# Row maxima by full products, a split wait for the two spreads, and layer-norm statistics taken two tiles at a time

## The chip, the core and the metric

The kernel runs on one core of one Trainium2 chip. The metric is the device time of one execution in microseconds (us), for a batch of 16 graphs. The engines named below are PE (TensorE, matrix products), DVE (VectorE), ACT (ScalarE), POOL (GpSimd) and SP (which only starts transfers here). Each runs its own list of instructions in order, and they meet through semaphores.

## The reference

`x` is (16, 512, 256) and `adj` is a 512 x 512 mask of zeros and ones. Four graph layers follow one another, each added to its input and normalised over the last axis:

```
x = layernorm(x + L0(x, adj))   # graph attention, 1 head of 128, slope 0.2, output beside h
x = layernorm(x + L1(x, adj))   # attention with 8 heads of 32, masked softmax over scores
x = layernorm(x + L2(x, adj))   # deg * (x Wi + b) + adj @ (x Wj)
x = layernorm(x + L3(x, adj))   # 4 graph attentions + 1 over their join, elu, feed-forward, layernorm
```

A graph attention has e = leaky(f_i + g_j), masked, softmax over j, times the values. In L1 the softmax needs a maximum for each row and head. Any value close to the maximum does, since it only shifts the exponent.

## The kernel before, in words

One graph has 512 nodes, held as T = 4 tiles of 128 rows (partitions). All weights stay in SBUF. Each graph's work is cut into six streams (pre, mid, second, back, att, tail), and each stream into phases. The string `TURNS` is an order of 148 phases written out by hand, and every engine walks through this same order and does its own part of each phase. `AHEAD` says which graph a stream works on in one walk: pre is two graphs ahead, mid and second are one ahead, back and att are at the current one, and tail is one behind. So one walk ("a pass") mixes four graphs, and the kernel is some 16 passes with a ramp at both ends. The eight PSUM banks are handed out to the products by the same order. `free` gives the wait for the previous user of a bank, `product_of` the wait for a product of PE, `moved` the wait for its read-out.

The places that matter here, with lines of the kernel before:

- **Rounded layout of the scores' maxima.** `row_maxima` (DVE, L1127) takes, for each head group g (2), tile t (4) and head hh (4), a masked maximum over 512 scores into one column of `max_c`. `max_to_rows` (PE, L638) lays these columns out as rows: 16 products, each with a left side of 128 x 32 (one column repeated 32 times) and `ident` on the right. They are float32, and each stands in the trace as two instructions. ACT then writes `max_rows` (L852), which the score products read (L684).
- **The spreads.** `mask_rows` (DVE, L1094 to L1109) computes for graph attention idx (0 to 5) a maximum and then a chain of small steps: z_max, m_max, top_f, low_f, low_f_hi, low_f_lo. `spread_f` (PE, L585) spreads top_f over one bank (4 products) and low_f_hi, low_f_lo over another (8 products). Both wait for low_f_lo. ACT then takes exponentials of both (L869, L873), DVE the larger of the two (`larger`, L1115), POOL cuts it by the mask (`cut`, L488), and PE multiplies with it (`attend`, L611).
- **Statistics.** There are five norms for each graph: n = 0, 1, 2 (semaphores and tiles "a"), 3 and 4 ("b"). `norm_stats` (DVE) does 4 bn_stats (L1065), 4 bn_aggr (L1069), and adds eps (L1071). POOL takes the root (`root`, L476) and DVE applies it (L1076, or L1313 and L1319 for n = 3). The sums ahead of them come in two halves of two tiles, j = 0 and 1: a00 and a01 (L1155, n = 0), w0 and w1 (L1204, n = 1), am0 and am1 (L1236, n = 2), e0 and e1 (L1304, n = 3). All four bn_stats stand behind both halves, in a phase of their own (stats0 to stats4). For n = 3 that phase belongs to the tail stream and so comes one pass later, behind the first two phases of back.

The end of a pass and the start of the next, in the order of `TURNS`: am0, a3(4, 0..3), am1, fb0, ht(4, 0), stats2, ht(4, 1), ab0 0, norm2, f0, f1, ab0 1, ab0 2, e0, ab0 3, e1; then x3, stats3, a00, a01, stats0, norm3, fg, wh, norm0, wh, x1. Phase "ab0 j" is `larger` and `cut` for tile j of idx 0, whose result the products a00 and a01 need.

Of the kernel before, what the change touches and what calls it, by code (L numbers as in the profile page):

```python
# [5 lines left out]
P = 128  # L6
# [72 lines left out]
def gat_mix_program(nc, x, x_t, adj, adj_t, w0, a0, wq_t, bq, wk_t, bk, wv_t, bv, wo_t, bo, w2_t, b2, wh, ah, wout,  # L79
# [13 lines left out]
    with ExitStack() as ctx:  # L93
# [46 lines left out]
        max_c = sb("max_c", [P, G1, T, HG])  # L140
        max_rows = sb("max_rows", [P, G1, N], F32R)
# [133 lines left out]
        def bank(key):  # L275
            return banks[place[key]]
# [84 lines left out]
        READY = 12  # L361
# [83 lines left out]
        def _(pool):  # L445
# [10 lines left out]
            pool.memset(neg_half[:], -0.5).then_inc(ready, 1)  # L456
            pool.memset(ones[:], 1.0).then_inc(ready, 1)
# [84 lines left out]
        def _(pe):  # L542
# [52 lines left out]
            def spread_f(b, idx):  # L595
                s = stream_and_slope(idx)[0]
                for key, columns in ((("top", idx), [top_f[:, idx, :]]),
                                     (("low", idx), [low_f_hi[:, idx, :], low_f_lo[:, idx, :]])):
                    for count in highest(b, *free(b, key), sig.value("low_f_lo_" + s, idx)):
                        pe.wait_ge(*count)  # L600
                    spread(bank(key), columns).then_inc(filled(key), 1)
# [30 lines left out]
            def max_to_rows(b, g):  # L632
                key = ("mr", g)
                for count in highest(b, *free(b, key), *[moved(("mx", g, t, hh)) for t in range(T) for hh in range(HG)]):
                    pe.wait_ge(*count)
                for t in range(T):
                    for hh in range(HG):
                        last = pe.matmul(bank(key)[hh * D1:(hh + 1) * D1, t * P:(t + 1) * P],  # L638
                                         max_c[:, g, t, hh:hh + 1].to_broadcast([P, D1]), ident[:], start=True, stop=True)
# [339 lines left out]
        def _(dve):  # L979
# [83 lines left out]
            def norm_stats(b, n, s, src):  # L1063
                for t in range(T):
                    dve.bn_stats(stats[s][:, t, :], src[:, t, :]).then_inc(sig.raised("stats_" + s, (n, t)), 1)  # L1065
                for t in range(T):
# [55 lines left out]
            def row_maxima(b, g, t, p):  # L1122
                for hh in heads_of("mx", p):
# [4 lines left out]
                                             ALU.add, ALU.max, max_c[:, g, t, hh:hh + 1]).then_inc(emptied(key), 1)  # L1128

# [11 lines left out]
            def mid_stream(b):  # L1141
                for j in range(2):
# [10 lines left out]
                    for i in range(2):  # L1153
# [3 lines left out]
                           .then_inc(emptied(key) if i else sig.raised("y0", 1 + j), 1)  # L1157
                yield "stats0"
                for count in highest(b, moved("a00"), moved("a01")):
                    dve.wait_ge(*count)  # L1160
                norm_stats(b, 0, "a", xa)
# [36 lines left out]
                for j in range(2):  # L1198
# [5 lines left out]
                    dve.tensor_tensor(two(xa, j), bank2(key), two(xa, j), ALU.add).then_inc(emptied(key), 1)  # L1204
                yield "stats1"
                for count in highest(b, moved("w0"), moved("w1")):
                    dve.wait_ge(*count)
                norm_stats(b, 1, "a", xa)
# [20 lines left out]
                for j in range(2):  # L1229
# [6 lines left out]
                    dve.tensor_tensor(two(sums3, j), bank2(key), two(sums3, j), ALU.add).then_inc(emptied(key), 1)  # L1236
                yield "stats2"
                for count in highest(b, moved("am0"), moved("am1")):
                    dve.wait_ge(*count)
                norm_stats(b, 2, "a", sums3)  # L1240
# [33 lines left out]
            def att_stream(b):  # L1274
# [24 lines left out]
                for j in range(2):  # L1299
# [4 lines left out]
                    dve.tensor_tensor(two(h_sb, j), bank2(key), two(h_sb, j), ALU.add).then_inc(emptied(key), 1)  # L1304

            def tail_stream(b):
                yield "stats3"
                for count in highest(b, moved("e0"), moved("e1")):
                    dve.wait_ge(*count)
                norm_stats(b, 3, "b", h_sb)  # L1310
# [11 lines left out]
                dve.wait_ge(*after(b, sig.value("y4", T - 1)))  # L1322
                norm_stats(b, 4, "b", h_sb)
# [43 lines left out]
```

## Time and profile before

| | us |
|---|---|
| median of 3 runs | 3035.15 (3034.45 to 3036.41) |
| the profiled execution's own time | 3030.52 |
| its span, first to last instruction | 3028.7 |
| busy: PE, DVE, ACT, POOL | 2717.7, 2071.9, 1223.2, 824.3 |
| mean granted clock of PE | 0.941 of full speed |
| PE waiting for POOL's cut masks (L611 for L488) | 66.8 + 26.6 |
| PE waiting for norm 0 or 1 (L564 for L1076) | 37.2 |
| PE waiting for low_f_lo (L585 for L1109) | 29.5 |

The page has a row of busy shares, the span in 40 slices, and the chain of work that ended last. PE is 58% of that chain and DVE 23%. The trace can also be asked for the instructions of an engine in order of time. There a row is start, duration, engine, line, operation and tiles, and a bracket gives the idle time before it and what ended it. A pass in the middle recurs almost to the tenth of a microsecond, so one pass (about 1400 to 1581 us) stands for the others.

### The profile page before, as it was taken

The numbers are of one execution on the slowest core, as the hardware profiler recorded it, in microseconds if no ns is written. First come the engines' busy times: TensorE is split into PE (matmuls) and PEld (weight loads), VectorE is DVE, ScalarE is ACT, GpSimd is POOL, SyncE is SP. The second block draws the span as 40 slices with busy tenths as digits, with TensorE's granted clock in tenths as the row PEclk, the third lists the DMA queues.
The fourth block names the chain that finished last, engine by engine and source line by source line (L and its number), as shares of the span: only waits on it lengthen the run. The fifth ranks groups of instructions, "written<-read, shape, count | busy, mean of one in ns | idle before, by whom it ended". The sixth has DMA issues, their size and how long they took to land.

```text
span 3028.7 us, 47655 instructions
## 1 busy us (share of the span) xinstructions
PE 2717.7 (90%) x17668; PEld 2020.4 (67%) x17668; DVE 2071.9 (68%) x5503; ACT 1223.2 (40%) x2273; POOL 824.3 (27%) x640
## 2 busy tenths in 40 slices
PE   5789899898989989899898989989899998989976
PEld 3376767667676766767677676776767667676664
DVE  5675875848677585876858677584866858577463
ACT  1234353443524344353443524434353434435341
POOL 1031322213232231422313232231422323132231
PEclk7789999998999989999998999989999998999987
DMA  4000000000000000000000000000000000000000
GB/s 134 1 15 1 22 1 15 8 8 15 1 15 8 15 8 1 22 1 15 8 8 15 1 15 8 15 8 1 22 1 15 8 15 8 1 8 8 1 8 7
DMA packets 29763, 36.74 MB, mean 12 GB/s; under 512 B 2272, under 2 KB 23648, under 8 KB 29536
## 3 DMA queue, kind: packets, MB, share of 16 engines
q1 hardware_dynamic: 29536, 33.69, 3.5%
q8 instruction: 145, 2.38, 0.3%
q14 instruction: 82, 0.67, 0.1%
HBM read 25.30 MB, written 8.39 MB: 11 GB/s over the span
## 4 chain that ended last, share of the span: by engine, by line
PE 58%; DVE 23%; issue 8%; ACT 6%; POOL 4%; DMA 0%; DVEq 0%; SPq 0%; POOLq 0%; ACTq 0%
PE bank L611 13%; PE bank L570 9%; PE bank L814 7%; DVE bank L1127 5%; PE bank L697 4%; PE bank L585 4%; PE bank L703 4%; PE bank L564 4%; PE bank L687 3%; PE bank L680 3%; POOL exp_b L488 3%; DVE picked L1094 2%; PE bank L823 2%; DVE o_t L1171 2%; PE bank L741 2%
## 5 line engine op out<-in xcount | busy, mean ns | idle before, releaser
L488 POOL TENSOR_TENSOR exp_b<-exp_b,edge_t 128x512 int32<-128x512 int32 x320 | 455.1, 1437 | 1075.4 <-DVE exp_b L1115 1075.4
L611 PE MATMUL bank<-vals_b,exp_b 128*128 128x257 f32 x2560 | 659.4, 403 | 78.1 <-POOL exp_b L488 66.8
L611 PEld LDWEIGHTS bank<-vals_b,exp_b 128*128 128x128 f32 x2560 | 481.0, 197 | 233.9 <-POOL exp_b L488 117.6
L957 ACT ACTIVATE h_sb<-bank,rden_g_b 128x256 f32<-128x256 f32 x320 | 151.6, 474 | 692.7 <-DVE rden_g_b L1286 692.6
L1127 DVE CUSTOM_DVE_ANT_0 bank<-bank,edge_bias 128x512 f32<-128x512 f32 x512 | 338.9, 720 | 17.1 <-PE bank L629 16.5
L1115 DVE TENSOR_TENSOR exp_b<-exp_b,low_b 128x512 f32<-128x512 f32 x320 | 271.7, 870 | 93.1 <-ACT low_b L873 91.1
L1094 DVE CUSTOM_DVE_ANT_0 picked<-bank,edge_bias 128x512 bf16<-128x512 f32 x384 | 241.4, 683 | 108.2 <-PE bank L585 108.2
L905 ACT ACTIVATE exp_a<-bank 128x512 f32<-128x512 f32 x512 | 263.9, 608 | 96.1 <-PE bank L687 96.1
L852 ACT ACTIVATE vals_b<-bank 128x512 f32<-128x512 f32 (+1 forms) x192 | 100.9, 537 | 480.4 <-PE bank L814 280.7
L476 POOL TENSOR_TENSOR rstd_a<-var_eps_a,neg_half 128x4 f32<-128x4 f32 x48 | 51.2, 1067 | 779.4 <-DVE var_eps_a L1071 779.4
L814 PE MATMUL bank<-wo_sb,ht_all 128*128 128x259 f32 x1024 | 233.6, 383 | 0.8 <-ACT ht_all L852 0.8
L1278 DVE TENSOR_SCALAR h_sb<-h_sb 128x256 f32<-128x256 f32 x320 | 104.3, 326 | 173.2 <-ACT h_sb L957 173.2
L814 PEld LDWEIGHTS bank<-wo_sb,ht_all 128*128 128x128 f32 x1024 | 192.8, 189 | 42.9 <-issue 13.6
L869 ACT ACTIVATE exp_b<-bank,fg_b 128x512 f32<-128x512 f32 x256 | 179.3, 700 | 47.9 <-PE bank L585 46.6
L873 ACT ACTIVATE low_b<-bank,fg_b 128x512 f32<-128x512 f32 x256 | 179.3, 700 | 5.7 <-DVE exp_b L1115 5.7
L1171 DVE RECIPROCAL o_t<-bank 128x512 f32<-128x512 f32 x32 | 107.4, 3358 | 99.7 <-PE bank L703 99.7
L570 PE MATMUL bank<-wh_hi,xu_hi 128*128 128x256 f32 x512 | 164.9, 322 | 2.2 <-DVE max_c L1127 1.2
L1281 DVE SCALAR_TENSOR_TENSOR h_sb<-bank,rden_g_b,h_sb 128x256 f32<-128x256 f32 x320 | 154.8, 484 | 11.3
L570 PE MATMUL bank<-wh_lo,xu_hi 128*128 128x256 f32 x512 | 152.9, 299 | 0.0
L570 PE MATMUL bank<-wh_hi,xu_lo 128*128 128x256 f32 x512 | 152.3, 297 | 0.0
L697 PE MATMUL bank<-exp_a,vals_a 128*32 128x512 f32 x1024 | 137.2, 607 | 12.0 <-issue 9.9
L680 PE MATMUL bank<-qk 32*128 32x512 f32 x1536 | 126.9, 431 | 13.0 <-DVE max_c L1127 5.9
(185 smaller groups left out, 5408.4 us busy)
## 6 DMA issues: line engine op xcount, KB each, us to landing
x_t<-in_x_t SPq DMA_DIRECT2D x16, 512.0 KB, 3.5
xa<-in_x SPq DMA_DIRECT2D x16, 512.0 KB, 3.7
out<-h_sb SPq DMA_DIRECT2D x16, 512.0 KB, 2.9
exp_b<-in_adj SPq DMA_DIRECT2D x1, 1024.0 KB, 7.4
edge_t<-in_adj_t SPq DMA_DIRECT2D x1, 1024.0 KB, 9.6
wo_sb<-in_L_gnn_W_out SPq DMA_DIRECT2D x1, 1024.0 KB, 8.4
ht_all<-in_L_gnn_W_heads SPq DMA_DIRECT2D x2, 512.0 KB, 7.4
ht_all<-in_L_gnn_a_heads SPq DMA_DIRECT2D x4, 256.0 KB, 7.2
```

Source lines behind the costliest of these rows:

```text
L488: pool.tensor_tensor(high_exp(idx, j).bitcast(I32), high_exp(idx, j).bitcast(I32), edge_t[:, j, :], ALU.mult)\
L570: last = pe.matmul(dst, lhs[a](k), rhs[z](k), start=k == 0 and i == 0, stop=k == ks - 1 and i == 2)
L611: last = pe.matmul(bank(key)[:, i * width:(i + 1) * width], high_exp(idx, c)[:, t * P:(t + 1) * P], vals[:, c, 0:width], start=c == 0, sto ...
L680: pe.matmul(bank(("st", g, t, hh))[:], qk_of[g][k_part][at, t * P:(t + 1) * P], qk_of[g][q_part][at, :], start=i == 0, stop=False)
L697: last = pe.matmul(bank(("o", g))[at, :], vals_a[:, t, h * D1:(h + 1) * D1], exp1(g, t, hh), start=t == 0, stop=t == T - 1)
L814: last = pe.matmul(bank(key)[:, 0:F + 3], ht_all[:, c, t * P:(t + 1) * P], wo3_sb[:, c, :], start=c == 0, stop=c == H3 * KF - 1)
L869: act.activation(high_exp(idx, j), bank(("top", idx))[:], ACT.Exp, bias=f_and_g(idx)[1][:, j:j + 1])\
L873: act.activation(low_exp(idx, j), bank(("low", idx))[:], ACT.Exp, bias=f_and_g(idx)[2][:, j:j + 1])\
L905: act.activation(exp1(g, t, hh), bank(key)[:], ACT.Exp, scale=SCALE1).then_inc(emptied(key), 1)
L1094: dve.tensor_tensor_reduce(picked[:, t % 2, :], bank(key)[:], edge_bias[:, t, :], 1.0, START_MAX, ALU.add, ALU.max, r["g_max"][:, t:t + 1] ...
L1115: dve.tensor_tensor(high_exp(idx, j), high_exp(idx, j), low_exp(idx, j), ALU.max)\
L1127: dve.tensor_tensor_reduce(bank(key)[:], bank(key)[:], edge_bias[:, t, :], 1.0, START_MAX, ALU.add, ALU.max, max_c[:, g, t, hh:hh + 1]).th ...
```

## The change

Four edits:

1. `max_cols`, a float32r tile of 4 x 128 columns, is zeroed at the start. When the last maximum of a group g is taken, DVE copies `max_c[:, g]` into every 32nd column of it, behind a wait for all 16 maxima and for PE's previous use of `max_cols`. `max_to_rows` then is 4 products with a 128 x 128 left side and `ident_r`, and waits for that copy. A row of the result holds its value only in the first of each 32 partitions, and the score product reads it with `first_row_r`, which picks that one.
2. `spread_f` lets the products of top_f wait for top_f alone.
3. The bn_stats of two tiles stand right behind the sum of these two tiles (behind a wait for that sum), for n = 0, 1, 2 and 3; the wait for both halves goes.
4. For n = 4 the four bn_stats keep their place, in two pairs, each behind its own two tiles.

```diff
+        max_cols = sb("max_cols", [P, T, P], F32R)
-        READY = 12
+        READY = 13
+            pool.memset(max_cols[:].bitcast(F32), 0.0).then_inc(ready, 1)
 def spread_f(b, idx):
-                for key, columns in ((("top", idx), [top_f[:, idx, :]]),
-                                     (("low", idx), [low_f_hi[:, idx, :], low_f_lo[:, idx, :]])):
-                    for count in highest(b, *free(b, key), sig.value("low_f_lo_" + s, idx)):
+                for key, columns, made_by in ((("top", idx), [top_f[:, idx, :]], "top_f_"),
+                                              (("low", idx), [low_f_hi[:, idx, :], low_f_lo[:, idx, :]], "low_f_lo_")):
+                    for count in highest(b, *free(b, key), sig.value(made_by + s, idx)):
 def max_to_rows(b, g):
-                for count in highest(b, *free(b, key), *[moved(("mx", g, t, hh)) for t in range(T) for hh in range(HG)]):
+                for count in highest(b, *free(b, key), sig.value("max_cols", g)):
-                    for hh in range(HG):
-                        last = pe.matmul(bank(key)[hh * D1:(hh + 1) * D1, t * P:(t + 1) * P],
-                                         max_c[:, g, t, hh:hh + 1].to_broadcast([P, D1]), ident[:], start=True, stop=True)
+                    last = pe.matmul(bank(key)[:, t * P:(t + 1) * P], max_cols[:, t, :], ident_r[:], start=True, stop=True)
-            def norm_stats(b, n, s, src):
-                for t in range(T):
+            def tile_stats(b, n, s, src, j):
+                for t in (2 * j, 2 * j + 1):
                     dve.bn_stats(stats[s][:, t, :], src[:, t, :]).then_inc(sig.raised("stats_" + s, (n, t)), 1)
+            def norm_stats(b, n, s):
 def row_maxima(b, g, t, p):
+                if t == T - 1 and HG - 1 in heads_of("mx", p):
+                    for count in highest(b, *[moved(("mx", g, t, hh)) for t in range(T) for hh in range(HG)],
+                                         product_of(("mr", 1 - g), 0 if g else -1)):
+                        dve.wait_ge(*count)
+                    dve.tensor_copy(max_cols[:].rearrange("p t (h c) -> p t h c", c=D1)[:, :, :, 0], max_c[:, g])\
+                       .then_inc(sig.raised("max_cols", g), 1)
 # behind the sum of a0{j}, and in the same way of w{j}, am{j}, e{j}:
+                    dve.wait_ge(*after(b, moved(key)))
+                    tile_stats(b, 0, "a", xa, j)
                 yield "stats0"
-                for count in highest(b, moved("a00"), moved("a01")):
-                    dve.wait_ge(*count)
-                norm_stats(b, 0, "a", xa)
+                norm_stats(b, 0, "a")
                 yield "stats4"
-                dve.wait_ge(*after(b, sig.value("y4", T - 1)))
-                norm_stats(b, 4, "b", h_sb)
+                for j in range(2):
+                    dve.wait_ge(*after(b, sig.value("y4", 2 * j + 1)))
+                    tile_stats(b, 4, "b", h_sb, j)
+                norm_stats(b, 4, "b")
```

## Rows read from the trace of the kernel before

**Rows 1.** Waits of PE in one pass, 1400 to 1581: total us, times, longest.
```profile
PE bank L564 <- DVE xa L1076: 1.9, 1, 1.9
...
PE bank L585 <- DVE low_f_lo L1109: 1.1, 1, 1.1
```
**Rows 2.** Instructions in order of time, the mask of idx 5 and its spread.
```profile
1401.18 0.16 DVE L1102 TENSOR_TENSOR top_f<-vals_b,m_max_b 128x4 fp32r<-128x4 f32 x1
...
1401.77 0.16 DVE L1109 TENSOR_TENSOR low_f_lo<-low_f_b,low_f_hi 128x4 fp32r<-128x4 f32 x1
...
1402.08 0.63 PE L585 MATMUL bank<-ident_r,top_f 128*128 128x128 f32 x4 [1.08 <-DVE low_f_lo L1109]
1402.55 0.28 PE L585 MATMUL bank<-ident_r,low_f_hi 128*128 128x128 f32 x1
```
**Rows 3.** DVE in order of time, from the second half of ab0 to e1.
```profile
1429.84 1.64 DVE L1115 TENSOR_TENSOR exp_a<-exp_a 128x512 f32<-128x512 f32 x1 [0.26 <-ACT exp_a L873]
1431.40 0.68 DVE L1304 TENSOR_TENSOR h_sb<-bank,h_sb 128x512 f32<-128x512 f32 x1
1432.00 1.38 DVE L1115 TENSOR_TENSOR exp_a<-exp_a 128x512 f32<-128x512 f32 x1
```
**Rows 4.** POOL in order of time, the last two cuts of ab0.
```profile
1431.56 1.27 POOL L488 TENSOR_TENSOR exp_a<-exp_a,edge_t 128x512 int32<-128x512 int32 x1 [0.63 <-DVE exp_a L1115]
1433.46 1.26 POOL L488 TENSOR_TENSOR exp_a<-exp_a,edge_t 128x512 int32<-128x512 int32 x1 [0.63 <-DVE exp_a L1115]
```
**Rows 5.** DVE in order of time, the wait for a01.
```profile
1439.63 0.17 DVE L1151 RECIPROCAL rden_g_a<-bank 128x2 f32<-128x2 f32 x1 [1.28 <-PE bank L611]
```
**Rows 6.** PE in order of time: products a0, then x1.
```profile
1434.78 4.81 PE L611 MATMUL bank<-vals,exp_a 128*128 128x129 f32 x26 [1.40 <-POOL exp_a L488]
...
1448.53 2.21 PE L564 MATMUL bank<-ident,xa 128*128 128x128 f32 x8 [1.88 <-DVE xa L1076]
```
**Rows 7.** A line of the statistics: ns min/median/max in all passes.
```profile
L1065 DVE BATCH_NORM_STATS2 stats_b<-h_sb x128: 401/408/428, 351.3 to 3022.0; 128x6 f32<-128x256 f32 x128
```
**Rows 8.** DVE in order of time, behind the last maximum of group 0.
```profile
1484.15 1.29 DVE L1115 TENSOR_TENSOR exp_b<-exp_b,low_b 128x512 f32<-128x512 f32 x2
```
**Rows 9.** A small cast on DVE: ns min/median/max in all passes.
```profile
L1081 DVE CAST g_r<-fg_b x16: 175/1235/1245, 180.9 to 2884.6; 128x16 fp32r<-128x16 f32 x16
```
**Rows 10.** PE in order of time, the two layouts of maxima and what follows.
```profile
1485.62 1.08 PE L638 MATMUL bank<-ident,max_c 128*32 128x128 f32 x32
...
1526.28 1.06 PE L638 MATMUL bank<-ident,max_c 128*32 128x128 f32 x32
...
1530.77 0.97 PE L680 MATMUL bank<-qk 32*128 32x512 f32 x12 [0.15 <-DVE o_t L1174]
```
**Rows 11.** DVE in order of time, its longest idle time in the pass.
```profile
1519.23 0.69 DVE L1094 CUSTOM_DVE_ANT_0 picked<-bank,edge_bias 128x512 bf16<-128x512 f32 x1 [6.87 <-PE bank L585]
```
**Rows 12.** DVE and PE in order of time: am1, ht(4, 0), w1 and its statistics.
```profile
1420.12 0.69 DVE L1236 TENSOR_TENSOR sums<-bank,sums 128x512 f32<-128x512 f32 x1 [0.24 <-PE bank L762]
...
1421.21 1.06 PE L564 MATMUL bank<-ident,h_sb 128*128 128x128 f32 x8
...
1569.18 0.69 DVE L1204 TENSOR_TENSOR xa<-bank,xa 128x512 f32<-128x512 f32 x1 [4.47 <-PE bank L741]
1569.98 1.41 DVE L1065 BATCH_NORM_STATS2 stats_a<-xa 128x6 f32<-128x256 f32 x4
```
**Rows 13.** Stretches: us, busy (count) of PE, PEld, DVE, ACT, POOL; clock, DMA.
```profile
350.90:354.30 3.40, 3.29 (x30) 3.29 (x30) 3.33 (x14) 0.00 (x0) 1.03 (x2) 1.00 0.02 5
...
1434.80:1438.20 3.40, 3.40 (x17) 3.40 (x18) 3.33 (x14) 0.00 (x0) 1.09 (x1) 0.54 0.00 0
```
**Rows 14.** A line that runs once in a pass, three windows: when it started.
```profile
L1146 DVE TENSOR_TENSOR xa<-vals,xa x1: 684/684/684, 353.2 to 353.2; 128x512 f32<-128x512 f32 x1
L1146 DVE TENSOR_TENSOR xa<-vals,xa x1: 686/686/686, 532.5 to 532.5; 128x512 f32<-128x512 f32 x1
L1146 DVE TENSOR_TENSOR xa<-vals,xa x1: 683/683/683, 713.2 to 713.2; 128x512 f32<-128x512 f32 x1
```

More of the change, by code:

```diff
@@ L1204, in mid_stream @@
                     dve.tensor_tensor(two(xa, j), bank2(key), two(xa, j), ALU.add).then_inc(emptied(key), 1)
+                    dve.wait_ge(*after(b, moved(key)))
+                    tile_stats(b, 1, "a", xa, j)
                 yield "stats1"
-                for count in highest(b, moved("w0"), moved("w1")):
-                    dve.wait_ge(*count)
-                norm_stats(b, 1, "a", xa)
+                norm_stats(b, 1, "a")
                 yield "norm1"
@@ L1236, in mid_stream @@
                     dve.tensor_tensor(two(sums3, j), bank2(key), two(sums3, j), ALU.add).then_inc(emptied(key), 1)
+                    dve.wait_ge(*after(b, moved(key)))
+                    tile_stats(b, 2, "a", sums3, j)
                 yield "stats2"
-                for count in highest(b, moved("am0"), moved("am1")):
-                    dve.wait_ge(*count)
-                norm_stats(b, 2, "a", sums3)
+                norm_stats(b, 2, "a")
                 yield "norm2"
@@ L1304, in att_stream @@
                     dve.tensor_tensor(two(h_sb, j), bank2(key), two(h_sb, j), ALU.add).then_inc(emptied(key), 1)
+                    dve.wait_ge(*after(b, moved(key)))
+                    tile_stats(b, 3, "b", h_sb, j)
             def tail_stream(b):
                 yield "stats3"
-                for count in highest(b, moved("e0"), moved("e1")):
-                    dve.wait_ge(*count)
-                norm_stats(b, 3, "b", h_sb)
+                norm_stats(b, 3, "b")
                 yield "norm3"
```

## The prediction

> **What bounds the kernel now.** I read the page's busy shares first. PE is busy for 90% of the span and DVE for 68%, so neither is full and a pass is a relay. Then I read the waits of PE in one pass [rows 1], and then each engine in order of time around the places that the change touches. The reader is to see that the bound changes hands inside a pass of 180.8 us:
> - From 1401 to 1402.08 PE stands for 1.08 us until low_f_lo is there [rows 2]. The rest of this part (ACT's exponentials, POOL's cuts, the products a3) follows from that spread.
> - From 1429.84 DVE sets the pace: larger(0, 2), the sum e0, larger(0, 3) [rows 3]. Then come POOL's last cut [rows 4] and the products a0 [rows 6]. DVE waits 1.28 us for a01 [rows 5], and then PE waits 1.88 us for norm 0 [rows 6].
> - From 1467 to 1507 DVE runs almost without a gap (maxima, elu, larger), and PE has small gaps. From 1507.7 to 1577 PE runs without gaps, except for 0.15 us before the products of group 1, which wait for DVE's o_t [rows 10].
>
> Only an edit that lies on the engine that leads at its place is worth anything.
>
> **The spreads.** There are six a pass. At five of them no wait stands in front of PE's first product (in the waits of the pass the line has one entry, of 1.1 us [rows 1]), so they give nothing. At the sixth top_f is ready at 1401.34 and low_f_lo at 1401.93, and PE starts 0.15 us behind the latter [rows 2]. With the change the four products of top_f start at about 1401.49 and need 0.47 us (1402.08 to 1402.55 [rows 2]), so they end at 1401.96, before the low ones may start at 1402.08. The low ones start 0.47 us earlier than now. Everything up to the cuts follows them. Gain 0.47 us a pass, 16 times: **7.5 us**. Bounds: nothing, or the whole 1.08 us of the gap.
>
> **Statistics, the place that gains: a0.** Two of four bn_stats move into the 1.28 us in which DVE waits for a01 [rows 5]. Four take 1.41 us and one takes 0.41 [rows 7, 12], so one more costs 0.33 and two are worth 0.66. Norm 0 starts that much earlier, and PE was idle 1.88 us for it [rows 6].
>
> **Statistics, the place that costs: e0.** Two bn_stats now stand between the sum e0 and larger(0, 3). Their price is 0.66 plus the new wait for the sum, for which I take 0.11 (behind the sum that started at 1569.18 and took 0.69, the statistics began at 1569.98 [rows 12]). That would be 0.77 us on the path to a0. But larger(0, 3) takes 1.38 now because POOL's cut runs from 1431.56 to 1432.83 [rows 3, 4]. The same operation takes 1.29 us for two, 0.6 to 0.7 for one, while POOL is idle [rows 8]. The two bn_stats fill just that time (1432.19 to 1432.85), and this kind of instruction is never slowed (401 to 428 ns over all passes [rows 7]). larger(0, 3) then runs from 1432.85 to 1433.54 instead of ending at 1433.38. **Cost 0.15 us**; bounds 0 and 0.77. The Trainium skill (SBUF — State Buffer, "Who interferes with whom") says that a DVE instruction with two SBUF inputs and a POOL instruction that reads SBUF block each other, and that one with at most one SBUF input, outside the two-port modes, doesn't contend. The trace agrees [rows 3, 7]. Without that rule the cost would be 0.77, and the sum 10 us worse.
>
> **Statistics, the neutral places.** At w DVE waits 4.47 us between the halves [rows 12], and norm 1 is ready at 1574.4, while PE is busy to 1576.0 with the products before x2; nothing is late there now, so nothing is gained. At am0 the elu chain of a3(4) starts 0.77 later; 0.24 of this is idle time before am1, the statistics behind am1 lose 0.66, and the transposes of ht(4, 0) start at 1421.21 [rows 12] while the last elu ends at 1419.9. Nothing becomes late. At n = 4 nothing moves. The aggregations stay where they are.
>
> **Maxima, on PE.** 32 instructions in 1.0 us become 4, which take 0.47 like those of top_f [rows 2, 10]. The 0.55 us are worth something only where PE leads. At 1485.62 DVE leads, so nothing. At 1526.28 PE leads by a hair: the products at 1530.77 wait for o_t, whose reciprocal started at 1526.53, whatever the maxima do [rows 10]. So at most nothing again; PE would wait 0.7 us instead of 0.15.
>
> **Maxima, on DVE.** One copy of 16 columns for each group is new. Its nearest row is the cast of 16 columns, 0.175 us where POOL is idle and 1.235 where it isn't [rows 9]. With a wait in front and the slot behind I take **0.27 us** at group 0: POOL has no work between 1469.5 and 1484.92, and larger(1, 0) now starts at 1484.15 [rows 8]. This is in the stretch where DVE leads, so it is paid. At group 1 POOL is cutting and the copy may take the 1.2 us, but DVE idles 6.87 us soon after [rows 11], and what it feeds is needed 4 us later. Queued behind the waiting copy are larger(1, 0) to (1, 3) on DVE and POOL's cuts behind them; the wait for PE's previous use has long been met. Bounds for the copy: 0.1 and 1.2 us a pass. PE's new wait for max_cols ends at 1484.6, a microsecond before PE comes to it. The setup's memset lies under the first 14 us of transfers.
>
> **The sum by rows.** Spread -7.5. Norm 0: -0.66 in the 12 of 14 full passes in which DVE waits for a01 (below), -7.9. e0: +0.15 x 16 = +2.4. Copy: +0.27 x 16 = +4.3. At the very end the sums e0 and e1 stand alone and one pair of bn_stats falls into a gap of 1.04 us: -0.7. Together **-9.4 us**.
>
> **What the clock adds.** The products a0 run at the granted level 0.54 of full speed (1.2 GHz for most of the stretch) in 12 of 14 passes, as at 1434.8, and at full speed in two, as at 350.9 [rows 13]. PE had stood 1.40 us before it in both. The pass that follows 353.2 takes 179.3 us, the next one 180.7 [rows 14], and so do ten others (180.7 to 181.0). So the low level costs about 1.4 us a pass, by way of DVE's wait for a01. It keeps its place: the low stretches of one pass and the next lie 180.9 us apart. My reading is that passes settle where the low level hits a0, and that they recur with it. A pass that is 0.7 us shorter on its own cannot keep this beat and will meet it only sometimes. I take half of the 12 passes as freed: 6 x 1.4 = -8.4. This is an estimate from these rows, and the least certain term.
>
> Sum -17.8 us. The profiled execution took 3030.5, so 3012.7; the median of the runs is 4.6 above that execution, so I predict **3017 us**.
>
> **Rivals.**
> 1. The beat holds (chance 0.22). What a pass gains is given back to the clock: PE comes earlier to a stretch of low level that stays put, and passes still take 180.9. Ten passes within 0.3 us of each other speak for it. Only the end gains, giving 3034.
> 2. The sum is right and the clock gives nothing (0.17): passes lose 0.6 us each, and as many a0 products as before are at the low level: 3035.15 - 9.4 = 3026.
> 3. Slower (0.17): one more stretch at the low level in each pass. Such a stretch costs 1.4 us at a0. The 1.88 us of idle PE before x1, or the gaps before a3(0), get a new place against it, and the low level then falls on work that PE leads. It decides from 0.7 us a pass upwards, which is what the edits bring: (1.4 - 0.6) x 14 = +11, giving 3046.
> 4. An edit doesn't do what it says (in the others' ranges): bn_stats at e0 pay the full 0.77 (3027), or the copy is caught by POOL at group 0 for 1.2 us (3032).
>
> **How the numbers follow.** Main case 0.44, at 3017, own range 3007 to 3027. With rival 2 that makes 0.60 for faster by over 0.2% (6 us, about what a measurement can tell from no change), rival 1 gives 0.23 for the same, rival 3 and a bad rival 4 give 0.17 for slower. The range of 8 in 10 leaves out rival 3 and a little below: 3004 to 3038.
>
> **What would show it.** The wait of line L585 for low_f_lo falls from 1.08 to about 0.6 us a pass, and PE's idle time lies in front of the spread of top_f. DVE's wait for a01 holds two bn_stats. The wait of x1 for norm 0 falls from 1.88 to 1.3. larger(0, 3) takes 0.7 us, and a0 starts 0.15 later behind e0. The layout of maxima takes 0.5 us and the wait for o_t grows to 0.7. The copy takes 0.2 at group 0. L1146 recurs after 179 to 180.3 us with changing distance and more a0 products at full clock. If it still recurs after 180.9, rival 1 holds; if larger(0, 3) still takes 1.4 us or the copy over 1 us, the terms of e0 or the copy were wrong.

## The result

The changed kernel takes 3027.25 us (median of 15 runs, 3025.19 to 3030.54), the kernel before 3034.45 us in its 15 runs beside it (3030.23 to 3036.41). The ratio is 0.998, with a 95% interval of 0.9973 to 0.9987: 7.2 us less. The forecast was 17.8 us less (3017 us). The time lies in the range given, the sign is right, and the size is two fifths of the forecast.

The page of the changed kernel, its first lines:

```profile
span 3023.6 us, 45784 instructions
...
PE 2671.4 (88%) x16678; PEld 1986.2 (66%) x16772; DVE 2070.3 (68%) x5535; ACT 1224.0 (40%) x2273; POOL 825.6 (27%) x641
```

The span is 5.1 us shorter than before (3028.7). The line numbers move: the spreads are L588, the products a3 and a0 L614, the layout of maxima L640, bn_stats L1066, larger L1118, the copy L1137, the y0 sum that marks a pass L1156 (L1146 before).

**What the prediction asked to see.** First the spread, and the products a0 and x1, PE in order of time (columns: start us, length us, engine, line, operation, tiles; in brackets the idle time ahead and what ended it):

```profile
1400.30 0.63 PE L588 MATMUL bank<-ident_r,top_f 128*128 128x128 f32 x4 [0.46 <-DVE top_f L1105]
...
1433.28 3.17 PE L614 MATMUL bank<-vals,exp_a 128*128 128x129 f32 x26 [1.48 <-POOL exp_a L491]
...
1445.11 2.21 PE L567 MATMUL bank<-ident,xa 128*128 128x128 f32 x8 [3.15 <-DVE xa L1079]
```

The idle time now lies ahead of top_f and is 0.46 us instead of the 1.08 us ahead of the low columns [rows 2]. The 26 products of a0 take 3.17 us instead of 4.81 [rows 6]; their clock is the subject of a later paragraph. The wait of x1 has grown from 1.88 to 3.15 us, where 1.3 was expected: PE is through with a0 1.6 us sooner, and DVE is not that much sooner.

DVE and POOL in order of time, at e0, in the same pass:

```profile
1429.82 0.68 DVE L1314 TENSOR_TENSOR h_sb<-bank,h_sb 128x512 f32<-128x512 f32 x1
1430.53 0.75 DVE L1066 BATCH_NORM_STATS2 stats_b<-h_sb 128x6 f32<-128x256 f32 x2
1431.20 0.67 DVE L1118 TENSOR_TENSOR exp_a<-exp_a 128x512 f32<-128x512 f32 x1
...
1431.96 1.27 POOL L491 TENSOR_TENSOR exp_a<-exp_a,edge_t 128x512 int32<-128x512 int32 x1 [0.70 <-DVE exp_a L1118]
```

larger(0, 3) takes 0.67 us instead of 1.38 [rows 3]: the two bn_stats stand in the time of POOL's cut, as worked out. From the start of the sum e0 to the start of a0 it is 1429.82 to 1433.28, 3.46 us, against 1431.40 to 1434.78, 3.38 us, before [rows 3, 6]: a cost of 0.08 us (0.15 expected).

DVE in order of time, the two halves of norm 0:

```profile
1436.30 0.75 DVE L1066 BATCH_NORM_STATS2 stats_a<-xa 128x6 f32<-128x256 f32 x2
1436.97 0.15 DVE L1161 RECIPROCAL rden_g_a<-bank 128x2 f32<-128x2 f32 x1
...
1437.80 0.75 DVE L1066 BATCH_NORM_STATS2 stats_a<-xa 128x6 f32<-128x256 f32 x2
```

No idle time is left before the reciprocal of a01, where there was 1.28 us [rows 5].

The end of group 0's maxima, DVE in order of time, then all copies of the run, with their length in ns (min/median/max) and the idle time ahead of them:

```profile
1481.99 0.15 DVE L1130 DVE_READ_ACCUMULATOR2_ANT max_c<- 128x1 f32 x1
1482.54 0.18 DVE L1137 CAST max_cols<-max_c 128x16 fp32r<-128x16 f32 x1 [0.41 <-DVE max_c L1130]
1482.62 1.29 DVE L1118 TENSOR_TENSOR exp_b<-exp_b,low_b 128x512 f32<-128x512 f32 x2
...
L1137 DVE CAST max_cols<-max_c x32: 182/188/799, 70.4 to 2774.3; 128x16 fp32r<-128x16 f32 x32
...
  DVE max_c L1130: 12.5, 32
```

Here is the surprise. The copy takes 0.18 us as foreseen, but DVE stands still for 0.41 us ahead of it, though the last maximum that it waits for has ended. The last line says that the 32 copies had 12.5 us of such idle time ahead of them, 0.39 on the mean. larger(1, 0) starts 0.63 us after the last read of the accumulator began; in the kernel before both started at 1484.15 [rows 8]:

```profile
1484.15 0.14 DVE L1127 DVE_READ_ACCUMULATOR2_ANT max_c<- 128x1 f32 x1
```

PE's side of that edit is as forecast, PE in order of time:

```profile
1483.31 0.64 PE L640 MATMUL bank<-ident_r,max_cols 128*128 128x128 f32 x4
...
1529.31 0.97 PE L681 MATMUL bank<-qk 32*128 32x512 f32 x12 [0.58 <-DVE o_t L1184]
```

The layout is short, and PE waits 0.58 us for o_t instead of 0.15 [rows 10].

**Where the passes went.** When the y0 sum runs, in four passes in a row, and PE's granted clock in two stretches (columns as in [rows 13]), with the products a3(4) of two neighbouring passes:

```profile
L1156 DVE TENSOR_TENSOR xa<-vals,xa x1: 686/686/686, 1255.2 to 1255.2; 128x512 f32<-128x512 f32 x1
L1156 DVE TENSOR_TENSOR xa<-vals,xa x1: 686/686/686, 1434.9 to 1434.9; 128x512 f32<-128x512 f32 x1
L1156 DVE TENSOR_TENSOR xa<-vals,xa x1: 686/686/686, 1617.0 to 1617.0; 128x512 f32<-128x512 f32 x1
L1156 DVE TENSOR_TENSOR xa<-vals,xa x1: 686/686/686, 1796.6 to 1796.6; 128x512 f32<-128x512 f32 x1
```
```profile
1434.80:1438.20 3.40, 3.40 (x33) 3.40 (x32) 3.26 (x12) 0.00 (x0) 1.39 (x1) 1.00 0.02 5
1591.10:1594.50 3.40, 3.33 (x8) 2.69 (x9) 2.62 (x13) 0.47 (x1) 0.01 (x1) 0.54 0.03 10
```
```profile
1410.68 5.90 PE L614 MATMUL bank<-vals_b,exp_b 128*128 128x257 f32 x26 [0.53 <-POOL exp_b L491]
...
1591.16 7.59 PE L614 MATMUL bank<-vals_b,exp_b 128*128 128x257 f32 x26 [0.53 <-POOL exp_b L491]
```

Most passes take 179.7 and 182.1 us in turn. a0 runs at full clock (33 products in 3.4 us instead of 17 [rows 13]). But in the pass from 1434.9 to 1617.0 PE has the 0.54 level in a3(4), whose 26 products then take 7.59 us instead of 5.90. The stretch from the copy of fg to the first score product, with x1 and q0 in it, has more of the low level too. Here it is before, and then in two passes after (the third number from the end is the granted clock):

```profile
1445.50:1460.90 15.40, 12.76 (x70) 11.00 (x68) 13.64 (x39) 5.26 (x9) 6.07 (x6) 0.78 0.00 1
```
```profile
1442.20:1458.70 16.50, 12.84 (x60) 11.08 (x60) 13.70 (x39) 4.83 (x8) 6.64 (x6) 0.69 0.04 14
1262.60:1278.40 15.80, 13.15 (x70) 11.00 (x69) 13.48 (x38) 4.92 (x8) 6.77 (x6) 0.75 0.04 12
```

To see where each pass gains and loses, I divide the 13 passes between the y0 sum at 353.2 (before) or 350.2 (after) and that at 2703.0 or 2701.6 at ten events. fg is the bank with the f and g columns of L3, mx0 the score products of group 0 that the maxima are taken from, mi the first sum of layer L2, f the first product of L3's feed-forward. For max_rows and f the event is the load of the first product's weights. These are means of the distances, worked out from the start times of the instructions:

| from ... to | before, us | after, us | difference |
|---|---|---|---|
| y0 sum to DVE's copy of fg | 8.43 | 7.40 | -1.03 |
| to the first product mx0 | 15.39 | 15.93 | +0.54 |
| to the first product of max_rows | 31.71 | 32.41 | +0.70 |
| to the first reciprocal of o_t | 34.06 | 34.09 | +0.02 |
| to the sum w0 | 37.45 | 37.47 | +0.01 |
| to the first sum on sums (mi) | 22.38 | 21.94 | -0.45 |
| to the sum am0 | 7.88 | 7.88 | +0.01 |
| to the first product f | 9.60 | 10.39 | +0.79 |
| to the sum e0 | 8.33 | 8.34 | +0.01 |
| to the next y0 sum | 5.53 | 5.04 | -0.49 |
| the pass | 180.76 | 180.87 | +0.11 |

The steady passes have gained nothing. The span's 5.1 us were gained ahead of them (2.9, by the start of the y0 sum at 350.2 instead of 353.2) and behind the last y0 sum (3.7), and 1.5 were lost in the 13 passes: 2.9 - 1.5 + 3.7. In the ledger three gains stand against three losses: the spread (-0.45), the place at e0 and e1 (-0.49), a0 at full clock (-1.03) on one side; on the other the copy with its wait (+0.70), the low level in x1 and q0 (+0.54) and in a3(4) (+0.79).

### The profile page after: what moved, and what is told of

It reads as the page before. It is cut to its first block, busy times and chain, and to the rows that moved or that the text cites. A ratio compares the mean times of both kernels' runs of the same rounds, so it can differ in the third digit from the quotient of the medians.

```text
span 3023.6 us, 45784 instructions
## 1 busy us (share of the span) xinstructions
PE 2671.4 (88%) x16678; PEld 1986.2 (66%) x16772; DVE 2070.3 (68%) x5535; ACT 1224.0 (40%) x2273; POOL 825.6 (27%) x641
## 4 chain that ended last, share of the span: by engine, by line
PE 53%; DVE 27%; issue 9%; ACT 6%; POOL 4%; DMA 0%; DVEq 0%; another core or an unknown queue 0%; SPq 0%; POOLq 0%; ACTq 0%
PE bank L614 11%; PE bank L815 7%; PE bank L573 7%; DVE bank L1130 6%; PE bank L698 4%; PE bank L704 4%; PE bank L588 4%; PE bank L681 3%; POOL exp_b L491 3%; PE bank L567 3%; PE bank L688 3%; DVE picked L1097 2%; PE bank L824 2%; ACT h_sb L958 2%; PE bank L742 2%
## 5 line engine op out<-in xcount | busy, mean ns | idle before, releaser
L614 PE MATMUL bank<-vals_b,exp_b 128*128 128x257 f32 x2560 | 655.1, 401 | 91.2 <-POOL exp_b L491 72.5
L614 PEld LDWEIGHTS bank<-vals_b,exp_b 128*128 128x128 f32 x2560 | 477.3, 196 | 247.0 <-POOL exp_b L491 124.3
L1118 DVE TENSOR_TENSOR exp_b<-exp_b,low_b 128x512 f32<-128x512 f32 x320 | 259.9, 833 | 84.5 <-ACT low_b L874 84.2
L815 PEld LDWEIGHTS bank<-wo_sb,ht_all 128*128 128x128 f32 x1024 | 192.7, 189 | 43.0 <-issue 13.6
L698 PE MATMUL bank<-exp_a,vals_a 128*32 128x512 f32 x1024 | 137.2, 607 | 11.8 <-issue 9.9
L681 PE MATMUL bank<-qk 32*128 32x512 f32 x1536 | 126.7, 430 | 19.6 <-DVE o_t L1184 12.4
```

The costliest lines, as they stand in the source:

```text
L614: last = pe.matmul(bank(key)[:, i * width:(i + 1) * width], high_exp(idx, c)[:, t * P:(t + 1) * P], vals[:, c, 0:width], start=c == 0, sto ...
L681: pe.matmul(bank(("st", g, t, hh))[:], qk_of[g][k_part][at, t * P:(t + 1) * P], qk_of[g][q_part][at, :], start=i == 0, stop=False)
L698: last = pe.matmul(bank(("o", g))[at, :], vals_a[:, t, h * D1:(h + 1) * D1], exp1(g, t, hh), start=t == 0, stop=t == T - 1)
L815: last = pe.matmul(bank(key)[:, 0:F + 3], ht_all[:, c, t * P:(t + 1) * P], wo3_sb[:, c, :], start=c == 0, stop=c == H3 * KF - 1)
L1118: dve.tensor_tensor(high_exp(idx, j), high_exp(idx, j), low_exp(idx, j), ALU.max)\
```

## The experiments

Theory A is rival 1, the beat: passes keep 180.9 us because the clock gives back what they gain. Against it stood the view that each edit pays its own price. The other letters in the expectations name what is said beside them. All kernels were timed beside the kernel before, whose median was 3032.3 to 3035.3 us from one set of runs to the next; so a difference of two medians from different sets is uncertain by 2 or 3 us. "Mean pass" is that of the 13 passes above.

### One edit at a time

e1_rows_only is the kernel before with the maxima edit alone:

```diff
-                    for hh in range(HG):
-                        last = pe.matmul(bank(key)[hh * D1:(hh + 1) * D1, t * P:(t + 1) * P],
-                                         max_c[:, g, t, hh:hh + 1].to_broadcast([P, D1]), ident[:], start=True, stop=True)
+                    last = pe.matmul(bank(key)[:, t * P:(t + 1) * P], max_cols[:, t, :], ident_r[:], start=True, stop=True)
...
+                    for count in highest(b, *[moved(("mx", g, t, hh)) for t in range(T) for hh in range(HG)],
+                                         product_of(("mr", 1 - g), 0 if g else -1)):
+                        dve.wait_ge(*count)
+                    dve.tensor_copy(max_cols[:]...[:, :, :, 0], max_c[:, g])
```

> The kernel before with the maxima edit alone (max_cols, its copy on DVE, 4 full products). Theory A (the beat: PE's low clock level gives back or takes what the work changes, passes keep to 180.9 us on the mean): 3030 to 3036 us, mean pass 180.7 to 181.1. Rival B (times add up by the work on the leading engine): the copy and its wait take 0.63 us a pass where DVE leads (read from the changed kernel), so 3034 + 10 = 3044, mean pass 181.5.

Measured: 3044.5 us, ratio 1.0031 (1.002 to 1.0043), mean pass 181.5. It is slower by 11 us. By the ledger the stretch from mx0 to the product of max_rows grows by 0.63, with nothing of the other edits in it. The passes are not all longer: seven of the 13 take 180.8 to 181.0 us, as before, and five take 182.3 to 182.9. In the seven a0 runs at full clock, and a stretch between the score products (st, L681) and o_t has the low level instead. PE's clock in one of them, at a0 and there:

```profile
1624.20:1627.60 3.40, 3.40 (x31) 3.40 (x31) 3.33 (x14) 0.00 (x0) 1.08 (x1) 1.00 0.00 0
1694.60:1698.00 3.40, 3.40 (x20) 1.85 (x20) 3.36 (x11) 3.40 (x7) 1.17 (x1) 0.51 0.00 0
```

The stretch up to o_t grows by 0.76 on average, and in 12 of the 13 passes, the longer ones too. In a pass of 180.9 us, what a0 gives back (1.39, 7.25 against 8.64 in the first line of the ledger) is about what the copy (0.63) and the new low stretch (0.76) take.

e2_spread_only has the split wait alone:

```diff
-                    for count in highest(b, *free(b, key), sig.value("low_f_lo_" + s, idx)):
+                    for count in highest(b, *free(b, key), sig.value(made_by + s, idx)):
```

> The kernel before with the split wait of the spreads alone. Theory A: passes stay at 180.9 on the mean, 3032 to 3035 us. Rival B: 0.47 us a pass less, mean pass 180.4, 3027 us.

Measured: 3026.58 us (3017.01 to 3030.15), ratio 0.9974 (0.9964 to 0.9985): 6.9 us less beside a term of 7.5, the time that rival B gave. The stretch to mi is shorter by 0.44, as priced. But the mean pass of the profiled execution (3027.07 us) is 180.75, which is what theory A expects, and not 180.4: a3(4) takes 0.65 more and x1 with q0 0.29, and a0 gives back 0.54. Of the 3.4 us by which its span is shorter (3025.3), 3.0 lie behind the last y0 sum. So the time agrees with the term, and the steady passes don't show where it comes from.

e3_stats_only has the statistics alone:

```diff
-                for count in highest(b, moved("e0"), moved("e1")):
-                    dve.wait_ge(*count)
-                norm_stats(b, 3, "b", h_sb)
+                    dve.wait_ge(*after(b, moved(key)))
+                    tile_stats(b, 3, "b", h_sb, j)
...
+                norm_stats(b, 3, "b")
```

(and so at a0, w, am and n = 4)

> The kernel before with the statistics edit alone. Theory A: 180.9 on the mean, less 1 to 2 us at the ends, 3030 to 3034. Rival B: the changed kernel's shorter passes show e to the next y0 0.5 us shorter and the path to norm 0 shorter too, so at least 0.5 a pass, 3026 or less.

Measured: 3029.72 us, ratio 0.9989 (0.9979 to 0.9999), 3.7 us less, between the two expectations. The term was 5.5 without the clock (7.9 less 2.4). The mean pass is 180.88, as theory A has it, in a profiled execution of 3034.42 us, one of the slowest of the ten. From e0 to y0 it is 5.03 us instead of 5.53 in every pass; the low level in a3(4) (+0.89) takes it back. The stretches to w0, to mi and to am0 are as before (37.45, 22.38, 7.90 us), so at w and am the statistics neither gain nor cost.

e4_no_rows is the changed kernel without the maxima edit, thus the other two together.

```diff
-                for count in highest(b, *free(b, key), sig.value("max_cols", g)):
+                for count in highest(b, *free(b, key), *[moved(("mx", g, t, hh)) for t in range(T) for hh in range(HG)]):
```

> The changed kernel with the maxima edit undone (statistics and spreads stay). Theory A: still 180.9 on the mean unless the pass without any low level gets too short for the beat; 3024 to 3028. Rival B: 0.63 us a pass less than the changed kernel, mean pass 180.3, 3017.

Measured: 3017.33 us (3014.55 to 3017.78), ratio 0.9942 (0.9927 to 0.9957), mean pass 179.8. So the maxima edit costs 10 us in the changed kernel too (3027.25 less 3017.33; 9 if each is taken from the kernel before beside it), and without it the kernel takes the time that I had forecast with it. That agreement is luck: the forecast had the copy in it, and half of the clock's gain. The beat as a rule falls: mean passes of 181.5 and 179.8 are not 180.9. But two of the four kernels, e2 and e3, do keep 180.8 and 180.9, and single passes in e1 come out there by another sum. The two good edits gain 6.9 and 3.7 alone and 16.1 together, 5.5 more than their sum.

### What in the maxima edit costs

e8_copy_only is the kernel before with DVE's copy and its waits, and with PE's 32 instructions as they were. Nobody reads the copy.

```diff
+                    for count in highest(b, *[moved(("mx", g, t, hh)) for t in range(T) for hh in range(HG)],
+                                         product_of(("mr", 1 - g), 0 if g else -1)):
+                        dve.wait_ge(*count)
+                    dve.tensor_copy(max_cols[:]...[:, :, :, 0], max_c[:, g])
```

> The kernel before with DVE's copy into max_cols and its waits alone; PE keeps its 16 products for each group, so nothing reads the copy. Theory C (the maxima edit loses by what DVE waits and copies where it leads, 0.63 us a pass, and PE's shorter layout is worth nothing): like the maxima edit alone, 3042 to 3046. Rival (PE's 0.55 us at each of the two layouts do count): 3048 or more, that is slower than the edit alone by up to 8 us.

Measured: 3043.55 us, ratio 1.0038 (1.0023 to 1.0053), which can't be told from e1 (3044.5). The loss is all on DVE's side as far as the runs can tell; the shorter layout on PE is worth nothing that a run shows. All copies of this kernel, as above:

```profile
L1137 DVE CAST max_cols<-max_c x32: 181/186/791, 71.5 to 2784.5; 128x16 fp32r<-128x16 f32 x32
...
  DVE max_c L1130: 12.5, 32
```

In e7_after_two_waits DVE waits only for the last of the 16 maxima, since it takes them in order itself, and for PE. The other waits of the list go:

```diff
-                    for count in highest(b, *[moved(("mx", g, t, hh)) for t in range(T) for hh in range(HG)],
+                    for count in highest(b, moved(("mx", g, T - 1, HG - 1)),
                                          product_of(("mr", 1 - g), 0 if g else -1)):
```

> The changed kernel in which DVE waits ahead of the copy for the last maximum alone and for PE's previous use, not for all 16 maxima (the others are earlier in the same queue). If the 0.41 us of idle time ahead of the copy is the taking of some eight waits one behind another, it falls to about 0.1 and st0 comes 0.3 us earlier in the pass; if it is the way from the accumulator's read to the semaphore, it stays 0.4. Time: theory A 3024 to 3028, rival B 3022.

Measured: 3020.73 us (3018.93 to 3024.2), ratio 0.9959 (0.9944 to 0.9974), 6.5 us less than the changed kernel by the medians, 4.4 if each is taken from the kernel before beside it. DVE in order of time, and all copies of the run (no idle time stands under them any more):

```profile
1477.07 0.14 DVE L1130 DVE_READ_ACCUMULATOR2_ANT max_c<- 128x1 f32 x1
1477.25 0.18 DVE L1137 CAST max_cols<-max_c 128x16 fp32r<-128x16 f32 x1
1477.34 1.29 DVE L1118 TENSOR_TENSOR exp_b<-exp_b,low_b 128x512 f32<-128x512 f32 x2
...
L1137 DVE CAST max_cols<-max_c x32: 182/190/1096, 70.9 to 2765.6; 128x16 fp32r<-128x16 f32 x32
```

larger(1, 0) starts 0.27 us behind the start of the last read, where it was 0.63. The 0.41 us of idle time were the list of waits itself: the maxima lie in several banks, each with a semaphore of its own, and with the last maximum alone the gap is gone, so it wasn't the way from that maximum's read to its semaphore. That DVE takes the waits one after the other though all are met is how I read it. 0.36 us in 16 passes are 5.8 us. From mx0 to max_rows the most frequent length is 31.9 us before, 32.2 here and 32.6 in the changed kernel (worked out from the start times): 0.25 for the copy and 0.38 for the list. In time the copy that is left costs 3.4 us (3020.73 less e4's 3017.33), near the 4.3 of the forecast, but the intervals of e7 and e4 overlap.

e9_direct takes the copy away too: the reductions write their column straight into a max_cols for each group, and PE makes four full products.

```diff
-                                             ALU.add, ALU.max, max_c[:, g, t, hh:hh + 1])
+                                             ALU.add, ALU.max, max_cols[:, g, t, hh * D1:hh * D1 + 1])
```

> Statistics and spreads as changed; the reductions of the maxima write straight into every 32nd column of a max_cols for each group, without a copy, and PE waits for the 16 maxima as before and makes 4 full products. Theory C: like the kernel without the maxima edit, 3014 to 3019. Rival (PE's shorter layout counts): 3010 or less. If the strided target of the reduction costs DVE time, more than 3020.

Measured: 3013.64 us (3012.26 to 3017.14), ratio 0.9938 (0.9921 to 0.9954), just under theory C's 3014 to 3019. Beside e4's 0.9942 the intervals lie on each other: with or without the shorter layout, the time is the same. It is 13.6 us less than the changed kernel (11.8 by the kernels before beside them), and does all that its edits were to do.

### What the clock takes

e5_warm_before is the kernel before with products that nobody reads in PE's idle time: 11 ahead of a00, 24 ahead of x1, 6 ahead of q0.

```diff
+            def fill(dst, n):
+                for _ in range(n):
+                    pe.matmul(dst, ident_r[:], ident_r[:], start=True, stop=True)
...
+                if n == 1 and k == 0:
+                    fill(bank(key)[:, 0:P], 24)
```

> The kernel before with products that nobody reads in PE's idle time: 11 ahead of a00, 24 ahead of the transposes x1, 6 ahead of q0. If PE's low level comes from these idle times, it goes there, and passes lose the 1.4 us at a0 and more before the first maxima: 3005 to 3015, mean pass below 179.5. If the fill is itself late work, passes get longer, 3040. Its use is the comparison with the next one.

Measured: 3024.06 us (3019.91 to 3032.46), ratio 0.9972 (0.9963 to 0.9982), thus 8.2 us less for more work. That is short of the 3005 to 3015 that I expected: the low level goes only in part. Its passes take 178.4 us (in five of the 13) or 180 to 181.2, the longer ones with low stretches in a3(4), in x1 or ahead of o_t, and the mean granted clock rises from 0.941 to 0.960.

e6_warm_after is the changed kernel with the same fill (the edit as in e5).

> The changed kernel with the same fill. Theory A: with PE at full clock in both, the edits show their own worth: statistics and spreads less the copy, 0.47 + 0.5 - 0.63 = about 0.3 us a pass, so 4 to 8 us below the filled kernel before, each pass alike. Rival B says the same difference as without the fill, 7 us; what tells them apart is whether passes stop alternating (179.7 and 182.1).

Measured: 3011.34 us (3010.73 to 3011.64), ratio 0.9926 (0.991 to 0.9943): 15.9 us less than the changed kernel, and 12.7 less than e5, where 4 to 8 were expected by A and 7 by B. The passes still take two lengths in turn, 178.2 and 180.25; the longer ones have the low level in a3(4). So even with the idle times filled PE isn't at full clock throughout, and the 12.7 us aren't the edits' own worth.

e11_warm_no_rows is e4 with the fill.

> Statistics and spreads as changed, no maxima edit, with the fill of PE's idle time. The copy taken out of the filled changed kernel (3011): theory B (times add) gives 3011 - 10 = 3001, mean pass 178.5; if the clock gives it back, 3008 or more.

Measured: **2995.77 us** (2994.18 to 2998.68), ratio 0.9875 (0.986 to 0.9889), the best of all, 5 us below the 3001 of theory B. Mean pass 178.2, the shortest 177.3. PE in order of time, the fill (L559) and a0 (L621 here):

```profile
1241.97 1.45 PE L559 MATMUL bank<-ident_r 128*128 128x128 f32 x11
1243.25 0.88 PE L621 MATMUL bank<-vals,exp_a 128*128 128x129 f32 x6
1244.69 3.17 PE L621 MATMUL bank<-vals,exp_a 128*128 128x129 f32 x26 [0.56 <-POOL exp_a L488]
```

The idle time ahead of the last 26 products is 0.56 us instead of 1.40 [rows 6], and they run at full clock. The shortest passes of three filled kernels give the edits' price where the clock takes least: 178.4 before (e5), 177.3 without the maxima edit, 178.2 with it (e6). The two good edits bring 1.1 us a pass, and the maxima edit takes 0.9 of it back.

e12_warm_direct is e9 with the fill.

> The version with maxima written straight into max_cols, with the fill. Theory C: within 3 us of the filled kernel without the maxima edit, about 3000. It should be below both kernels of the study, by 30 us and 24 us.

Measured: 2999.89 us (2993.68 to 3002.72), ratio 0.988 (0.9864 to 0.9897), 4.1 us from e11 where I expected at most 3; the intervals overlap, and the runs don't tell the two apart.

### Whether the place at e0 pays

e10_e_late is e4 with the four bn_stats of e0 and e1 behind the head of the tail again.

```diff
-                    dve.wait_ge(*after(b, moved(key)))
-                    tile_stats(b, 3, "b", h_sb, j)
...
                 yield "stats3"
+                for j in range(2):
+                    dve.wait_ge(*after(b, moved(f"e{j}")))
+                    tile_stats(b, 3, "b", h_sb, j)
```

> Statistics and spreads as changed, no maxima edit, but the bn_stats of e0 and e1 at their old place behind x3. Theory D (the pair behind e0 stands in time in which larger(0, 3) would be blocked by POOL's cut, so it costs 0.1 and saves 0.5): larger(0, 3) takes 1.3 us again, e to the next y0 5.5 us, time 3017 + 0.5 x 15 = 3024. Rival (the pair behind e0 is a cost on the path to a0): 3010 to 3015.

Measured: 3018.06 us, but from 3004.88 to 3027.96 in ten runs, ratio 0.9949 (0.9933 to 0.9965), not to be told from e4 (3017.33). That is neither theory D's 3024 nor its rival's 3010 to 3015. The profiled execution took 3004.88 us, the fastest of the ten. DVE in order of time:

```profile
1419.92 1.38 DVE L1117 TENSOR_TENSOR exp_a<-exp_a 128x512 f32<-128x512 f32 x1
1421.23 0.68 DVE L1306 TENSOR_TENSOR h_sb<-bank,h_sb 128x512 f32<-128x512 f32 x1
```

larger(0, 3) takes 1.38 us again, and from e0 to y0 it is 5.53 us, as before, instead of 5.03. So the mechanism is shown, 0.50 us a pass on DVE. It isn't shown that it is worth time: those 8 us (16 x 0.50) are missing in the comparison. In the profiled run the passes are even (eleven of 13 between 178.95 and 179.41), and a3(4) is at full clock in all of them. It seems that the clock's pattern gave this kernel what the place took; no run shows that alone.

## Why the prediction was right or wrong

The step that failed is the clock's term: that the low level leaves a0 in half of the passes, at 1.4 us each, and costs nothing elsewhere (-8.4 us). The runs showed that it does leave a0, and in every second pass comes up in a3(4) and costs more in x1 and q0, so that the clock gave back nothing in the steady passes (+0.30 us each). The second failure is the size of the copy, 9 to 11 us instead of 4.3. Over 16 passes the forecast -17.8 us is 1.1 us less a pass; the 13 steady passes got 0.11 us longer, and what was gained came at the two ends, 6.6 us of the span. So it is luck, and no support for the sum, that the time lies within the range. Term by term:

**Spread: right in mechanism and in size at its place.** 0.45 us a pass against 0.47. The engine that leads there was read rightly. That e2 gained 6.9 us of 7.5 is partly luck, since its profiled passes are no shorter than before.

**Statistics at e0: right in mechanism and size on the path to a0** (0.08 against 0.15; larger(0, 3) 0.67 against 0.7). One reading behind it was loose: in [rows 8] POOL starts a cut at 1484.92, so only the first of the two larger ran with POOL idle; the 0.67 us here bear the figure out all the same. What I overlooked is on the other side of the ledger. The bn_stats fill a time in which larger would have been held up, so DVE itself is through 0.49 us sooner, and y0 starts earlier in every pass. With a0 at full clock, the stretch from e0 to the copy of fg took 5.53 + 7.25 = 12.78 us before and 5.04 + 7.31 = 12.35 after. So the statistics bring 0.43 there too, where I had put nothing. At the low level it is 5.53 + 8.64 = 14.17 before and 5.03 + 8.48 = 13.51 in the only such pass of the 13, 0.66, the net of my terms being 0.51 (0.66 less 0.15). At w, am and in the layout of n = 4 I had put nothing; for w and am e3 bears that out. What the place at e0 is worth in time stays open (e10).

**Copy: the term that was mis-sized.** I took 0.27 us a pass, "With a wait in front and the slot behind", within bounds of 0.1 and 1.2. By the ledger the stretch grew by 0.70 (0.63 in e1, which has no other edit, and 0.12 in e4, which lacks this one), and the runs of e1, e8 and e4 put it at 9 to 11 us in all, instead of 4.3. I had priced one wait, and with one wait for the maxima (e7) the stretch most often grows by 0.25 us, just my term; the edit puts a list on DVE's queue, and the list alone is 0.36 to 0.41 us. The same list stood on PE before, where PE had time for it. Moving a wait to the engine that leads was the step that I didn't cost. The list is 4.4 to 6.5 us of the kernel's time (e7).

**Layout on PE: right.** Worth nothing; e8 and e1 agree, and the wait for o_t grew from 0.15 to 0.58 (0.7 expected).

**The clock: right in place, wrong in sum.** I took half of 12 passes as freed at a0, 8.4 us. (Passes of 180.7 to 181.1 us are ten in all, not ten beside the first.) In fact a0 ran at full clock in all but the first of the 13 passes, 1.3 us each. From e0 to the copy of fg such a pass is 14.17 - 12.35 = 1.82 us shorter than one with the low level before, where my terms give 0.66 + 1.4 - 0.15 = 1.91. So the local gain came, and in ten more passes of the 13 than before, where I had taken six. But the low level didn't all go. In about every second pass it lies in a3(4), at 1.68 us, and x1 and q0 have more of it in all of them but the first. There is less of it in all (the granted clock of a whole pass is 0.97 or 0.96 after, and it was 0.95 or 0.96 before, as the stretches below show, after and then before), but it lies on work that PE leads.

```profile
1255.20:1434.90 179.70, 163.81 (x1045) 122.07 (x1050) 126.86 (x342) 76.29 (x142) 51.36 (x39) 0.97 0.03 10
1434.90:1617.00 182.10, 164.96 (x1044) 122.86 (x1050) 127.33 (x341) 76.41 (x142) 51.40 (x39) 0.96 0.03 10
```
```profile
1255.90:1436.90 181.00, 168.00 (x1106) 125.43 (x1105) 127.23 (x339) 76.29 (x142) 51.34 (x39) 0.95 0.03 10
1436.90:1617.70 180.80, 166.79 (x1106) 124.43 (x1106) 127.21 (x339) 76.31 (x142) 51.36 (x39) 0.96 0.03 10
```

The net of the three is 0.54 + 0.79 - 1.03 = +0.30 us a pass. Instead of 8.4 us the clock gave nothing in the steady passes. I had seen that a freed stretch can pass to another place, and set it aside as a rival with a chance of its own instead of as a term of the main sum.

**The rivals.** Rival 1 has the passes of the changed kernel for it (180.87 on average, 180.76 before), the mean passes of e2 and e3 (180.75 and 180.88), and seven passes of e1. Against it, other mean passes lie at 181.5 (e1), 181.2 (e8), 180.1 (e7), 180.0 (e9), 179.8 (e4) and, with the fill, down to 178.2. They don't follow the work alone either: e10 has 0.5 us more of it a pass than e4 and a mean pass of 179.3. A fixed beat is ruled out; that the clock takes back a part of what a pass gains is not. In the changed kernel the mean stayed as the sum of six terms that cancel. Rival 2 named nearly this time, 3026, but with a0 at the low level, which it isn't. Rival 3 half came true: one more low stretch in every second pass, paid for by a0. The bad case of rival 4, the copy caught by POOL at group 0, didn't happen (0.18 us there); the copy cost what it did for another reason.

**What stays open.** Why the low level takes turns between a3(4) and other places, why two edits together gain 5.5 us more than one by one, and why the ends gain 6.6 us (behind the last y0 sum e2 has 3.0 of the 3.7, and e3 0.7). That it is the clock's pattern is argued from the low stretches of the profiles, and not shown: no run holds the pattern fixed while it changes the work.

## What to carry to other kernels

Cost the waits that an edit moves as well as its instructions: on the engine that leads at that place, a list of waits that are long met took 0.4 us, and waiting for the last event of an ordered series did the same with no idle time that the profile shows. Put small work of the kind that isn't held up into the time in which another engine would block the next instruction; here it then cost 0.08 us on the path, though no run shows the gain in time. And before counting on a stretch at the full clock, ask where the low one goes: filling short idle times of PE with products that nobody reads was worth more (8 us for the kernel before, 14 to 16 for the changed one, 22 to 23 for e4) than the three edits together (7).

## What the runs showed of the hardware that I had not expected

- A list of waits on DVE, all for events that have passed, goes with idle time ahead of each of 32 copies: 0.41 us at group 0 and 0.39 on the mean. With two waits there is none.
- The same copy of 16 columns takes 0.18 us with POOL idle and up to 0.80 (1.10 in e7); in the pass shown the one of 0.80 us, at 1508.96, stands in POOL's cuts from 1506.71 to 1509.71.
- With idle times of 1.4 to 1.9 us on PE, a few in a 180 us pass, there are stretches at the 1.2 GHz level whose place changes from pass to pass. The same program then has passes of two lengths in turn, 179.7 and 182.1 us. With products in these idle times the granted clock over the span rises from 0.941 to 0.960 (e5), from 0.950 to 0.955 (e6) and from 0.949 to 0.961 (e11). One idle time doesn't settle it: PE stood 1.40 us ahead of a0 both at 1434.8 before, where a0 then had the low level, and at 1624.2 in e1, where it had the full clock.
- A reduction may write its result straight into every 32nd column of a wide float32r tile at the same length as before (median 729 ns against 731 for the reduction, 140 against 142 for the read), which makes a copy needless (e9).
